# Attention inside a fused cross-attention and expert kernel: probabilities and folded values as float16 pairs

## The chip, the cores and the metric

The kernel runs on one core of a Trainium2 chip. The metric is the device time of one execution in microseconds (us), lower is better. A core has TensorE (PE) for matrix products, VectorE (DVE), ScalarE (ACT) and GpSimd (POOL) for elementwise work, and SyncE (SP), which here only issues transfers. The engines run side by side, each its own list of instructions in order, and meet through semaphores.

## The reference

Four sequences of 512 tokens with 256 features attend to 64 context rows each, then pass a mixture of eight experts with two chosen for each token:

```python
x = x + tanh(g_xattn) * xattn(layernorm(x), ctx, Wq, Wk, Wv, Wo, bo)
x = x + tanh(g_ffn)  * ffn(layernorm(x), ...)
# xattn: 16 heads of 64
q, k, v = patch @ Wq, ctx @ Wk, ctx @ Wv
attn = softmax(q k^T / 8)           # over 64 context rows, for each head
out = (attn v) @ Wo + bo
# ffn: out = 0.5 gelu(x @ shared_W + b) + sum over the 2 best experts of w_e (gelu(x @ W1[e] + b1) @ W2[e] + b2), then a layernorm
```

All inputs and outputs are float32.

## The kernel before, in words

**Preparation (0 to 53 us).** The context side is small, so it is folded once. For each sequence and head the query weights are folded with the keys into `A16` (features x 64 context rows, float16 high and low halves), and the values with the output weights into `VO` (64 context rows x 256 output features, float32). With 16 heads, `VO` for one sequence is eight blocks of 128 rows x 256. The preparation is a list of 45 groups; TensorE fills one of eight PSUM banks for each group (`claim(n)` waits until group n - 8 has been evicted), and ScalarE or VectorE copies it out (`evac(n)` in the streams of both). The last 16 groups, n from `VO0` = 29 to 44, make `VO`: here odd groups are evicted by ScalarE (line 627) and even ones by VectorE (line 803). The groups that make `A16` are evicted by both: ScalarE writes the high half (line 617), then VectorE writes the rounded-off rest (line 793). `split_group(n)` says which groups these are. Among its evictions, after every fourth group, ScalarE has a `split_high`: it waits for a quarter of an expert's weights in the `stage` buffer (two slots), writes its float16 high half (line 286) and scales the slot (line 287). GpSimd then subtracts (line 294), and only then SyncE fetches the next quarter into that slot.

**Attention (53 to 195 us).** 16 tiles of 128 tokens, one for each step, in a software pipeline over `step(g, u)` with i = 2g + u from 0 to 17. Steps 0 to 3 and 12 to 17 are written out, 4 to 11 are a hardware loop of two turns. In step i:

- TensorE makes the first half of the scores of tile i (4 + 2 products, lines 1203 and 1207), transposes the probabilities of tile i - 1 in two halves (line 1223), makes the second half of the scores, transposes the normed input of tile i + 1 (line 1157) and the normed output of tile i - 2 (line 1239), and then multiplies the eight transposed blocks of probabilities of tile i - 1 with the eight blocks of `VO` into `O_ps` (line 1247). The router's product for tile i - 2 closes the step (line 1256).
- VectorE subtracts the row maxima for each half of the scores (`shift`: lines 858 and 861), makes the low half of the next transposed input (line 844), sums the exponentials and inverts the sums (875, 879, twice), then adds `O_ps` times tanh(g) to `X` for tile i - 1 (line 883) and takes its statistics (887, 891).
- ScalarE evicts both halves of the transposed probabilities (line 666), norms tile i - 2 (671), exponentiates (675, 687), evicts two small transposes (603, 683), splits a quarter of an expert's weights (286, 287), and norms the input of tile i + 2 (597).
- GpSimd divides the exponentials by their sums (line 487, two halves), makes the inverse deviation for tile i - 1 (494, 498, 502), takes the low half of the split quarter (294) and adds two biases to `X` (509, 482).

The probabilities after line 487 lie in `E`, their transposes in PSUM (`PT_ps`) and then in `PT` (float32).

**Routing and experts (195 to 534 us).** The router's results for all tiles are sorted into 39 expert tiles; each is gathered, goes through two products in float16 halves (lines 1332, 1344, 1348), and is added back. This part begins when the router's product of the last tile is there, and the change touches one wait in it (line 1179, of the shared expert's product).

The order of every engine's work is the order in which the code is written; no planner stands behind it.

## Time and profile before

| | us |
|---|---|
| median of 3 runs | 538.21 |
| lowest and highest | 536.66 and 538.3 |
| the profiled execution | 536.22 |
| its span, first to last instruction | 534.5 |
| TensorE busy | 466.5 |
| VectorE busy | 333.7 |
| ScalarE busy | 303.9 |
| GpSimd busy | 273.4 |

The profile records one execution. The span lies 1.7 us under that execution's own time, and the execution 2.0 us under the median of the runs. The mean granted TensorE clock was 0.938 of the full 2.4 GHz.

### The profile page before, as it was taken

The page shows a single profiled execution, that of the slowest core. Times are in us where ns is not written, and L with a number is a line of the kernel's source. Part 1 is how long each engine was busy: PE and PEld are TensorE (multiplying, and loading weights), DVE is VectorE, ACT ScalarE, POOL GpSimd, SP SyncE. Part 2 cuts the span into 40 slices and gives each one's busy share as a digit, 9 for nine tenths or more (in the row PEclk, how much of TensorE's full clock was granted, in tenths as well). Part 3 has the DMA queues.
Part 4 walks back from the last instruction along what each step waited for, and adds up shares of the span by engine and source line. Part 5 has one row for each costly group of instructions (what it writes and reads, how often), then busy time and mean ns, then how long its engine had stood idle before and what let it go on. Part 6 is the DMA issues. An engine that isn't in the chain of part 4 may idle for free.

```text
span 534.5 us, 10396 instructions
## 1 busy us (share of the span) xinstructions
PE 466.5 (87%) x2544; PEld 302.6 (57%) x2545; DVE 333.7 (62%) x768; ACT 303.9 (57%) x689; POOL 273.4 (51%) x262
## 2 busy tenths in 40 slices
PE   4898889999999989988999999999999999998000
PEld 4776467777777755545555555555555555554000
DVE  0786757767777449816656666666666666666283
ACT  1698677667677637124545656565656565555040
POOL 4547778778788865512333333333434343342163
PEclk9999989999999995679999999999999999999655
DMA  6944333233233235141222222222222222222423
GB/s 249 370 138 151 104 114 107 83 109 95 91 109 118 89 130 157 39 148 29 43 41 29 41 40 45 39 41 39 39 39 39 39 39 39 39 40 31 132 76 118
DMA packets 35260, 46.23 MB, mean 86 GB/s; under 512 B 3298, under 2 KB 30755, under 8 KB 35107
## 3 DMA queue, kind: packets, MB, share of 16 engines
q1 hardware_dynamic: 26064, 33.82, 19.0%
q0 software_dynamic: 7536, 10.36, 12.0%
q10 hardware_dynamic: 1634, 1.75, 1.1%
q8 instruction: 12, 0.20, 0.1%
q14 instruction: 14, 0.11, 0.1%
HBM read 32.29 MB, written 11.53 MB: 82 GB/s over the span
## 4 chain that ended last, share of the span: by engine, by line
PE 68%; DVE 10%; DMA 7%; ACT 5%; POOL 4%; issue 4%; POOLq 0%; SPq 0%; ACTq 0%; DVEq 0%
PE PS L1332 18%; PE PS L1344 12%; PE PS L1247 9%; PE PS L1322 7%; PE PS L1348 6%; PE PS L1203 4%; DMA AT<-xn_rows,gslot 2%; DMA stage<-L_ffn_W 2%; PE PS L1207 2%; PE PS L1223 2%; PE PS L1301 2%; PE PS L1121 2%; DVE AT L968 2%; POOL WE L294 1%; DMA AT<-acc_rows 1%
## 5 line engine op out<-in xcount | busy, mean ns | idle before, releaser
L737 ACT ACTIVATE AT<-PS,b1T 128x128 f32<-128x128 f32 x312 | 88.6, 366 | 93.9 <-PE PS L1322 93.9
L1332 PE MATMUL PS<-WE,R 128*128 x468 | 108.9, 383 | 0.0
L562 POOL DMA_INDIRECT acc_rows<-AT,sslot x39 | 61.9, 1586 | 88.2 <-DVE AT L1039 88.2
L1011 DVE SCALAR_TENSOR_TENSOR AT<-AT 128x512 f16<-128x512 f32 x78 | 54.0, 692 | 84.4 <-ACT AT L742 84.4
L1344 PE MATMUL PS<-WE,AT 128*128 x312 | 103.7, 379 | 3.2 <-ACT AT L742 1.8
L1348 PE MATMUL PS<-WE,AT 128*128 x312 | 85.1, 273 | 0.4 <-DVE AT L1011 0.2
L541 POOL DMA_INDIRECT AT<-xn_rows,gslot x39 | 38.6, 990 | 90.4 <-DVE gslot L985 80.6
L294 POOL TENSOR_TENSOR WE<-stage,WE 128x1024 f16<-128x1024 f32 (+1 forms) x32 | 69.6, 2180 | 21.3 <-ACT stage L287 20.7
L1332 PEld LDWEIGHTS PS<-WE,R 128*128 128x128 f16 x468 | 46.2, 99 | 48.0 <-issue 2.2
L1247 PE MATMUL PS<-WE,AT 128*128 128x256 f32 (+1 forms) x256 | 60.1, 389 | 0.0
L1022 DVE COPY AT<-PS 128x512 f32<-128x512 f32 x78 | 50.1, 683 | 5.6 <-PE PS L1332 5.6
L1247 PEld LDWEIGHTS PS<-WE,AT 128*128 128x128 f32 x256 | 48.5, 195 | 6.8 <-ACT AT L666 0.2
L742 ACT ACTIVATE AT<-AT 128x512 f16<-128x512 f32 x78 | 49.1, 629 | 2.5
L1344 PEld LDWEIGHTS PS<-WE,AT 128*128 128x128 f16 x312 | 30.5, 98 | 33.6 <-issue 4.8
L1322 PE MATMUL PS<-ident,AT 128*128 128x128 f32 x312 | 42.2, 278 | 3.0 <-issue 2.9
L1322 PEld LDWEIGHTS PS<-ident,AT 128*128 128x128 f32 x312 | 33.9, 141 | 15.0 <-issue 13.7
L286 ACT ACTIVATE WE<-stage 128x1024 f16<-128x1024 f32 (+1 forms) x32 | 33.7, 1053 | 7.1 <-DMA stage<-L_ffn_W 6.9
L487 POOL TENSOR_TENSOR AT<-AT,rinv 128x512 f32<-128x512 f32 x32 | 32.7, 1043 | 6.3 <-DVE rinv L879 6.3
L1348 PEld LDWEIGHTS PS<-WE,AT 128*128 128x128 f16 x312 | 30.5, 98 | 7.9 <-DVE AT L1011 1.2
L1203 PE MATMUL PS<-WE,BUF 128*128 128x512 f16 (+1 forms) x128 | 32.8, 378 | 1.7 <-ACT BUF L603 0.9
L287 ACT ACTIVATE stage<-stage 128x1024 f32<-128x1024 f32 x32 | 33.5, 1047 | 0.0
L858 DVE TENSOR_REDUCE mx<-PS 128x8 f32<-128x512 f32 x32 | 22.1, 690 | 16.2 <-PE PS L1207 15.6
(166 smaller groups left out, 694.8 us busy)
## 6 DMA issues: line engine op xcount, KB each, us to landing
stage<-L_ffn_W SPq DMA_DIRECT2D x30, 512.0 KB, 3.5
X<-x SPq DMA_DIRECT2D x4, 512.0 KB, 12.8
xn_rows<-BUF SPq DMA_DIRECT2D x16, 128.0 KB, 1.7
XR<-BUF SPq DMA_DIRECT2D x16, 128.0 KB, 2.0
acc_rows<-XR SPq DMA_DIRECT2D x4, 512.0 KB, 3.2
AT<-acc_rows SPq DMA_DIRECT2D x4, 512.0 KB, 6.9
out<-X SPq DMA_DIRECT2D x4, 512.0 KB, 2.9
WE<-L_xattn_Wk SPq DMA_DIRECT2D x2, 512.0 KB, 6.9
```

Of the source, the lines that this page charges most:

```text
L294: pool.tensor_tensor(at(W16[:, :, 1, :], k), stage[:, s, :], at(W16[:, :, 0, :], k), ALU.subtract).then_inc(pool_lo, 1)
L562: pool.indirect_dma_start(acc_dram, bass.IndirectOffsetOnAxis(ap=scol[s], axis=0), ys[:, s, :], None, compute_op=ALU.add).then_inc(sc[s], 16)
L737: m = act.activation(g32[:, j, :], PS[:, 2 + h, P * (j % 4):P * (j % 4 + 1)], ACT.Gelu, bias=b1T[:, bass.ds(e * HC + j, 1)], scale=1 / W_S ...
L742: act.activation(g16[:, 0, 4 * h:4 * h + 4, :].rearrange("p j n -> p (j n)"), g32[:, 4 * h:4 * h + 4, :].rearrange("p j n -> p (j n)"), AC ...
L1011: dve.scalar_tensor_tensor(g16[:, 1, part, :].rearrange("p j n -> p (j n)"), g32[:, part, :].rearrange("p j n -> p (j n)"), H_SCALE, g16[: ...
L1022: dve.tensor_copy(h32[:, BANK * h:BANK * (h + 1)], PS[:, h, :]).then_inc(h_ready, 1)
L1203: pe.matmul(S_ps[h], xnT16[u][:, HIGH, c, :], a, start=(c == 0 and w == HIGH), stop=False)
L1247: m = pe.matmul(O_ps, PT[:, v, j, :], at(VO[:, :, j, :], b), start=(j == 0), stop=(j == JC - 1))
L1322: m = pe.transpose(PS[:, 2 + h, P * j:P * (j + 1)], h32[:, c0:c0 + P], ident[:, :])
L1332: m = pe.matmul(PS[:, h, :], xsT16[:, a, c, :], wp, start=(n == 0 and a == HIGH), stop=(n == 3))
L1344: pe.matmul(PS[:, 4, :].rearrange("p (a n) -> p a n", a=2), g16[:, HIGH, j, :], w, start=(j == 0), stop=False, skip_group_check=True)
L1348: m = pe.matmul(PS[:, 4, 0:D], g16[:, LOW, j, :], w[:, 0, :], start=False, stop=(j == HC - 1), skip_group_check=True)
```

## The change

`VO` and `PT` are kept as float16 high and low halves in the bytes that held float32. The high half is the scaled value in float16, the low half is what that rounding left off. The product of line 1247 becomes three float16 products into the same sum: high x high, low x high and high x low. The groups from 29 on become split groups. The low half of the transposed probabilities is a new VectorE operation between `shift(0)` and `shift(1)`, two for each step. The scales (64 x 16) are taken back in the operand of line 883, which is made by a new operation of one column on GpSimd.

```diff
--- before.py
+++ after.py
@@ -42,6 +42,8 @@
 A_SCALE = 64.0
+P_SCALE = 64.0
+VO_SCALE = 16.0
 ACC_SCALE = 2.0
@@ -77,7 +79,7 @@
         A16 = W16e[:, B:2 * B, 0:DC]
-        VO = WE[:, B:2 * B, half:].rearrange("p b (j n) -> p b j n", j=JC)
+        VO16 = WE[:, B:2 * B, half:].bitcast(f16).rearrange("p b (j w n) -> p b j w n", j=JC, w=2)
         stage = sb("stage", [P, 2, QW])
@@ -92,7 +94,7 @@
         E = AT[:, 0:2 * HID].rearrange("p (s n) -> p s n", s=2)
-        PT = AT[:, 2 * HID:].rearrange("p (s j n) -> p s j n", s=2, j=JC)
+        PT16 = AT[:, 2 * HID:].bitcast(f16).rearrange("p (s w j n) -> p s w j n", s=2, w=2, j=JC)
         OH_lo = AT[:, 0:2048].bitcast(f16).rearrange("p (n m) -> p n m", m=P)
@@ -142,6 +144,7 @@
         tg = sb("tg", [P, 2])
+        tgs = sb("tgs", [P, 1])
         b1T = sb("b1T", [P, EXPERTS * HC])
@@ -200,6 +203,7 @@
             sem(n) for n in "mx_ready shifted sum_ready rinv_ready x2_ready st2_ready mv2_ready".split()]
+        pTl_ready, tgs_ready = sem("pTl_ready"), sem("tgs_ready")
         p_ready, bo_added, ve2_ready, pow2_ready, rstd2_ready = [
@@ -316,7 +320,7 @@
 
-            return A0 <= n < VT0
+            return A0 <= n < VT0 or n >= VO0
 
@@ -453,6 +457,7 @@
             pool.wait_ge(ld_small, 16 * 6)
+            pool.tensor_scalar(tgs[:, :], tg[:, 0:1], 1 / (P_SCALE * VO_SCALE), None, ALU.mult).then_inc(tgs_ready, 1)
             pool.tensor_scalar(bo_bc[:, :], bo_bc[:, :], tg[:, 0:1], None, ALU.mult).then_inc(bo_ready, 1)
@@ -624,7 +629,8 @@
                     b, j = divmod(2 * (n - VO0), JC)
-                    m = act.activation(VO[:, b, j:j + 2, :].rearrange("p j n -> p (j n)"), bank, ACT.Copy)
+                    m = act.activation(VO16[:, b, j:j + 2, 0, :], bank.rearrange("p (j n) -> p j n", j=2), ACT.Copy,
+                                       scale=VO_SCALE)
                 m.then_inc(pre_act, 1)
@@ -663,8 +669,8 @@
                         wait(act, o_mm, i - 2)
-                        act.activation(PT[:, v, 4 * h:4 * h + 4, :].rearrange("p j n -> p (j n)"), PT_ps[h],
-                                       ACT.Copy).then_inc(pT_ready, 1)
+                        act.activation(PT16[:, v, 0, 4 * h:4 * h + 4, :].rearrange("p j n -> p (j n)"), PT_ps[h],
+                                       ACT.Copy, scale=P_SCALE).then_inc(pT_ready, 1)
                 if not static or i >= 2:
@@ -800,7 +806,8 @@
                     b, j = divmod(2 * (n - VO0), JC)
-                    m = dve.tensor_copy(VO[:, b, j:j + 2, :].rearrange("p j n -> p (j n)"), bank)
+                    m = dve.scalar_tensor_tensor(VO16[:, b, j:j + 2, 1, :], bank.rearrange("p (j n) -> p j n", j=2),
+                                                 VO_SCALE, VO16[:, b, j:j + 2, 0, :], ALU.mult, ALU.subtract)
                 m.then_inc(pre_dve, 1)
@@ -836,7 +843,7 @@
                     row_means(1)
-            dve.wait_ge(tanh_ready, 1)
+            dve.wait_ge(tgs_ready, 1)
 
@@ -864,6 +871,13 @@
                     shift(0)
+                if not static or 1 <= i <= TILES:
+                    for h in range(2):
+                        wait(dve, pT_ready, 2 * i - 2 + h + 1)
+                        rows = slice(4 * h, 4 * h + 4)
+                        dve.scalar_tensor_tensor(PT16[:, v, 1, rows, :].rearrange("p j n -> p (j n)"), PT_ps[h],
+                                                 P_SCALE, PT16[:, v, 0, rows, :].rearrange("p j n -> p (j n)"),
+                                                 ALU.mult, ALU.subtract).then_inc(pTl_ready, 1)
                 if not static or i < TILES:
@@ -880,7 +894,7 @@
                     wait(dve, bo_added, i)
-                    dve.scalar_tensor_tensor(at(X, i - 1), O_ps, tg[:, 0:1], at(X, i - 1), ALU.mult, ALU.add
+                    dve.scalar_tensor_tensor(at(X, i - 1), O_ps, tgs[:, :], at(X, i - 1), ALU.mult, ALU.add
                                              ).then_inc(x2_ready, 1)
@@ -1159,7 +1173,7 @@
                 if n == X_GROUP:
-                    pe.wait_ge(pre_act, act_count(GROUPS - 8))
+                    evacuated(pe, GROUPS - 8)
                     transpose_x(0, 0)
@@ -1176,7 +1190,7 @@
                 elif t in (4, 6):
-                    pe.wait_ge(pT_ready, 2 * TILES)
+                    pe.wait_ge(pTl_ready, 2 * TILES)
                 elif t % 2 == 0:
@@ -1217,7 +1231,7 @@
                         wait(pe, p_ready, 2 * i - 2 + h + 1)
-                        wait(pe, pT_ready, 2 * i - 4 + h + 1)
+                        wait(pe, pTl_ready, 2 * i - 4 + h + 1)
                         for j in range(4):
@@ -1244,7 +1258,11 @@
                             wait(pe, pT_ready, 2 * i - 2 + j // 4 + 1)
-                        m = pe.matmul(O_ps, PT[:, v, j, :], at(VO[:, :, j, :], b), start=(j == 0),
+                            wait(pe, pTl_ready, 2 * i - 2 + j // 4 + 1)
+                        high = at(VO16[:, :, j, HIGH, :], b)
+                        pe.matmul(O_ps, PT16[:, v, HIGH, j, :], high, start=(j == 0), stop=False)
+                        pe.matmul(O_ps, PT16[:, v, LOW, j, :], high, start=False, stop=False)
+                        m = pe.matmul(O_ps, PT16[:, v, HIGH, j, :], at(VO16[:, :, j, LOW, :], b), start=False,
                                       stop=(j == JC - 1))
```

## Rows read from the trace of the kernel before

**Rows 1.** The page's first part: busy time, share of the span, instructions.

```profile
PE 466.5 (87%) x2544; PEld 302.6 (57%) x2545; DVE 333.7 (62%) x768; ACT 303.9 (57%) x689; POOL 273.4 (51%) x262
```

**Rows 2.** The windows: busy us of each engine, granted clock, DMA share, GB/s.

```profile
70.00:72.00 2.00, 0.50 (x3) 0.26 (x4) 0.96 (x2) 2.00 (x5) 2.00 (x2) 1.00 0.00 0
72.00:74.00 2.00, 2.00 (x7) 1.70 (x8) 1.25 (x4) 1.47 (x4) 1.68 (x2) 0.60 0.90 299
...
90.00:98.00 8.00, 8.00 (x46) 5.99 (x45) 5.79 (x13) 5.63 (x11) 5.78 (x8) 1.00 0.31 99
```

**Rows 3.** The chain that ended last, attention: start us, us, what.

```profile
72.38 5.14 PE PS L1247 x16
...
81.78 3.46 PE PS L1247 x16
...
105.65 3.47 PE PS L1247 x16
...
109.27 0.49 DVE X L883
...
113.85 3.50 PE PS L1247 x16
...
153.70 3.46 PE PS L1247 x16
...
169.13 3.46 PE PS L1247 x16
```

**Rows 4.** The timeline of VectorE, step 10: start us, us, line, [idle before].

```profile
137.28 0.69 DVE L858 TENSOR_REDUCE mx<-PS 128x8 f32<-128x512 f32 x1 [0.66 <-PE PS L1207]
138.09 0.69 DVE L861 TENSOR_TENSOR AT<-PS,mx 128x512 f32<-128x512 f32 x1
138.70 0.42 DVE L844 TENSOR_TENSOR BUF<-PS,BUF 128x256 f16<-128x256 f32 x1
...
139.74 0.20 DVE L879 RECIPROCAL rinv<-rsum 128x8 f32<-128x8 f32 x1
...
140.53 0.20 DVE L879 RECIPROCAL rinv<-rsum 128x8 f32<-128x8 f32 x1
141.53 0.48 DVE L883 SCALAR_TENSOR_TENSOR X<-PS,tg,X 128x256 f32 x1 [0.79 <-PE PS L1247]
...
142.84 0.18 DVE L891 BATCH_NORM_AGGREGATE mv<-st 128x2 f32<-128x6 f32 x1 [0.24 <-DVE st L887]
143.06 0.69 DVE L858 TENSOR_REDUCE mx<-PS 128x8 f32<-128x512 f32 x1
```

**Rows 5.** The timeline of VectorE, the same two operations in a written-out step.

```profile
172.63 0.48 DVE L883 SCALAR_TENSOR_TENSOR X<-PS,tg,X 128x256 f32<-128x256 f32 x1 [0.53 <-PE PS L1247]
...
173.61 0.18 DVE L891 BATCH_NORM_AGGREGATE mv<-st 128x2 f32<-128x6 f32 x1
```

**Rows 6.** The timeline of ScalarE and VectorE, the eviction of transposed probabilities, step 10.

```profile
135.63 1.08 ACT L666 ACTIVATE AT<-PS 128x512 f32<-128x512 f32 x2 [1.77 <-PE PS L1223]
...
135.93 0.69 DVE L861 TENSOR_TENSOR AT<-PS,mx 128x512 f32<-128x512 f32 x1
```

**Rows 7.** The timeline of TensorE among the experts: float16 products back to back.

```profile
330.38 0.27 PE L1348 MATMUL PS<-WE,AT 128*128 x1
330.38 0.10 PEld L1344 LDWEIGHTS PS<-WE,AT 128*128 128x128 f16 x1
330.49 0.38 PE L1344 MATMUL PS<-WE,AT 128*128 x1
```

**Rows 8.** The timeline of GpSimd, one written-out step from end to end.

```profile
173.88 0.22 POOL L494 TENSOR_SCALAR ve<-mv 128x1 f32<-128x1 f32 x1 [0.44 <-DVE mv L891]
...
178.78 2.04 POOL L487 TENSOR_TENSOR AT<-AT,rinv 128x512 f32<-128x512 f32 x2 [0.21 <-DVE rinv L879]
```

**Rows 9.** Line 617, all its instructions: ns, shortest/median/longest.

```profile
L617 ACT ACTIVATE WE<-PS x16: 577/628/693, 19.4 to 32.7; 128x512 f16<-128x512 f32 x16
```

**Rows 10.** The timeline of ScalarE at the end of the preparation.

```profile
41.94 1.06 ACT L286 ACTIVATE WE<-stage 128x1024 f16<-128x1024 f32 x1 [0.74 <-DMA stage<-L_ffn_W]
...
45.74 1.06 ACT L286 ACTIVATE WE<-stage 128x1024 f16<-128x1024 f32 x1 [0.82 <-DMA stage<-L_ffn_W]
...
52.13 0.37 ACT L603 ACTIVATE BUF<-PS 128x256 f16<-128x256 f32 x1
```

## The prediction

> **What bounds the kernel now.** I read the page's busy times first, then the windows over the attention, the chain of waits there, and then the timelines of single steps. TensorE is the busiest engine at 87% of the span [rows 1], and in the loop of the attention it is busy for the whole of a window at the full clock, with VectorE at 5.79 of 8 us [rows 2]. The chain tells two regimes apart [rows 3]. The product of line 1247 (I call it O) starts at 81.78 for step 3 and at 153.70 for step 12: nine steps, 71.92 us, 7.99 each. From 153.70 to 169.13, two written-out steps, it is 7.72 each, TensorE alone: 3.46 for O and 4.26 for all else. In the loop the chain also goes round: O from 105.65 ends at 109.12, VectorE adds it at 109.27, statistics, GpSimd's power and ScalarE's norm follow, and the next O starts only at 113.85. That is 4.73 us of latency plus 3.47 of O, 8.20. Most steps miss that by 0.2. So O sits in both bounds, and a shorter O can shorten a step until another engine takes over.
>
> **The product.** Removed per step: eight float32 products of 256 columns, 3.46 us. Added: 24 float16 products of 256 columns. The same form stands among the experts: one of 256 columns starts at 330.38 and the next product at 330.49, and the weight load of 0.10 us issued for it lies under it [rows 7]. So 0.11 each, 24 x 0.11 = 2.64, saved 0.82. Bounds: 0.107 (256 columns at 2.4 GHz) gives 2.57; if load and product ran one after the other (0.10 + 0.11) it would be 5.0 and the step would grow; the row shows them side by side, so I take 2.64. TensorE's step becomes 7.72 - 0.82 = 6.9, the latency round 8.20 - 0.83 = 7.4.
>
> **The new low halves on VectorE.** Two operations of 128 x 512 per step, one input in PSUM. Every such operation in rows 4 has a duration of 0.69. What counts is start to start: line 861 to the next is 0.61 (138.09 to 138.70), with a wait on the operation before it is 0.81 (137.28 to 138.09) [rows 4]. I take 0.65, bounds 0.61 and 0.81. They wait for ScalarE's eviction: its two halves end at about 136.2 and 136.7, and `shift(0)` ends at 136.62 [rows 6], so the first low half starts nearly at once and the second finds its input. Queued behind them on VectorE are `shift(1)`, the low transposed input, the sums and line 883; ScalarE's second exponential and GpSimd's division wait for those. Now VectorE idles 0.66 before `shift(1)` and 0.79 before line 883 [rows 4]; both idle times are filled.
>
> One VectorE step in the loop, start to start, with no idle [rows 4]: 858 to 861 0.81; 861 to the next 0.61; two lows 1.30; the second half 0.81 and 0.61; line 844 to the first inversion 1.04 (138.70 to 139.74); to the second inversion 0.79; that to line 883 about 0.17, its own 0.20 less the overlap; 883 to 891 1.31; 891 to the next step 0.22. Sum 7.67, so 7.7. That is above TensorE's 6.9 and the round of 7.4: **VectorE becomes the bound**, and a step goes from 7.99 to 7.7, not to 7.2.
>
> The Trainium skill ("VectorE: DVE Perf Modes", The DRAIN you can't avoid) says that the next VectorE operation does not start until the pipe of the one before is empty, with exceptions described further down. Taken strictly, each low would cost its 0.69 and a step 7.75, which is 0.6 us more over the attention; the trace disagrees for this pair of operations, which start 0.61 apart.
>
> In written-out steps the waits are cheaper: 883 to 891 takes 0.98 instead of 1.31 [rows 4, 5], and 858 to 861 is similarly shorter, so 7.67 - 0.33 - 0.16 = 7.2. GpSimd's own step there goes from 173.88 to 180.82 and can then begin again, 7.1 with a gap [rows 8]: it is just under. I take 7.2 against 7.72.
>
> - Steps 3 to 11: nine times (7.99 - 7.7) = **-2.6**. Bounds: -4.5 with a step at 7.5, and 0 with lows at 0.81 (7.67 + 0.32 = 7.99).
> - Three written-out steps from 153.70: 3 x 0.5 = **-1.5**, bounds -2.2 (TensorE's 6.9 plus jitter) and -0.6.
> - The step with the last scores has no line 844 and TensorE waits in it: **-0.3**, bounds 0 and -0.7.
> - The last O, which the router and then everything behind it wait for: **-0.8**.
>
> **Start-up of the attention.** O of step 2 takes 5.14 instead of 3.46 [rows 3], at a granted clock of 0.60 in that window, after two microseconds in which TensorE was busy for 0.50 [rows 2]. A shorter O is worth about 5.14 x 0.24 = 1.2 here. The low halves of steps 1 and 2 push VectorE by 1.3 each, but step 1 waits anyway for quarters of weights behind ScalarE's splitting. Net **-0.9**; bounds -2 (no half clock this time) and +1.5 (the lows come through in full in both steps, less the shorter O).
>
> **The end of the preparation.** ScalarE evicted eight of the last 16 groups and now evicts all: eight more of 128 x 512 into float16. Alone the same form takes 0.58 to 0.69 [rows 9]; one behind the other overlap to about 0.53. 8 x 0.53 = 4.2. Its order also holds the splits, and there it waits for a transfer for 0.74 and 0.82 us [rows 10]: 1.5 of the 4.2 fill that. ScalarE's last item, the eviction of the first transposed input at 52.13 [rows 10], comes 2.7 later. The scores of tile 0 need it. VectorE's evictions grow from eight copies to 16 operations of the same 0.69, but they come one behind each ScalarE eviction and have the splits to catch up; it ends about 0.7 after ScalarE, as before. TensorE's bank claims now wait for VectorE's low half; they are eight groups behind, and covered. Charge **+2.7**; bounds +1 (ScalarE catches up while TensorE waits) and +5.5 (eight at 0.69 and no idle filled). Everything after it hangs on it, the quarters of step 0 too, so nothing gives it back.
>
> **Parts at nothing.** Scaling within ScalarE's copies: the same instruction. The new one-column operation on GpSimd, some 0.2 us (as line 494 [rows 8]), in the preparation ahead of work that is needed tens of microseconds later. Line 883 with another scalar: the same form. The wait of line 1179 on the low half: VectorE has no scores left to shift by then, and it ends before TensorE's O, which needs it anyway. No transfer is added or moved. Routing and experts are as before.
>
> **Sum.** 2.7 - 0.9 - 2.6 - 1.5 - 0.3 - 0.8 = -3.4. The profiled execution would go from 536.22 to 532.8 (span 534.5 to 531.1). That execution lies 2.0 under the median of the runs, so against the median it is 538.2 - 3.4 = 534.8. The expected gain of 16 x 0.82 = 13 us on TensorE is thus mostly not there.
>
> **Rivals.**
>
> 1. *VectorE eats all of it: no change.* If each low half costs 0.81, with a wait in front as at 858 to 861, the loop's step stays at 7.99 and the written-out one is 7.5. Sum: 2.7 - 0.9 - 0 - 0.6 - 0.8 = +0.4, near 538.4. For it: the idle time on VectorE in a step is 0.66 + 0.79 = 1.45 and two lows at 0.69 are 1.4. Against it: the waits in question are fulfilled before VectorE gets there, and such pairs run 0.61 apart.
>
> 2. *The clock falls: slower.* TensorE idles 0.8 us in each 7.7 in the forecast, and near the end of the preparation it gets two gaps of about 2.4 us each (waiting for ScalarE's norm, which now stands behind four more evictions, and for the first transposed input, the 2.7 of above). The drop to half clock at 72 us came after a gap of that size, 69.5 to 71.9 [rows 2]. At half clock the first scores cost 1.3 more, their transposes and the second tile's scores 1.5; and where it happens within the loop too, one O more costs 2.6. One event in the preparation and two in the loop: 2.8 + 5.2 = +8 against the forecast, 542; one event alone, 537.6. It decides from the point where idle time in the loop lies in one piece and not in three. For it: the row. Against it: in the window from 70 to 72, with TensorE busy a quarter of it, the clock was still 1.00 [rows 2], and no gap of the forecast's loop is over 0.8 us.
>
> 3. *VectorE isn't the bound: the product's gain arrives.* If starts on VectorE are closer than I count and the round of 7.4 decides, a step is 7.3: nine times 0.7 is 6.3, three times 0.8 is 2.4, and 2.7 - 0.9 - 6.3 - 2.4 - 0.3 - 0.8 = -8.0, 530.2. Against it: the sum of 7.67 is made of measured starts, and only 0.17 of it is estimated.
>
> **How the numbers follow.** Forecast 0.55, with its own range 532.5 to 537. Rival 1 0.21, rival 2 0.16, rival 3 0.08. 0.3% of 538.2 is 1.6 us, about what a measurement of this kernel can tell from no change: faster means under 536.6, slower over 539.8. Faster: 0.50 of the forecast's 0.55, 0.08 of rival 3, 0.03 of rivals 1 and 2: 0.61. Same: 0.05 from the forecast, 0.14 of rival 1 and 0.02 of rival 2: 0.21. Slower: the rest, 0.18. The range 531.0 to 540.0 leaves out most of rival 3 and the dear half of rival 2, about 0.17.
>
> **What would show it.** In the profile after: line 1247 with 24 products in about 2.64 us for each step; VectorE in the loop with nearly no idle before line 858 and line 883, and the chain of waits through the attention on VectorE instead of TensorE; VectorE about 7.4 busy of 8 us; steps 7.7 apart in the loop and 7.2 after it; the first scores near 55.3 instead of 52.65. I am wrong if TensorE still has no idle time in the loop, if the steps are 8.0 apart or under 7.4, if the first scores start before 54, or if a granted clock under 1.00 shows between 80 and 180 us.

## The result, and the profile after

The changed kernel took 530.44 us (median of 4 runs, 529.65 to 531.74), the kernel before 537.43 beside it (535.42 to 538.3). The ratio is 0.9889, with a 95% interval of 0.9861 to 0.9917: 6.0 us faster, 4.5 to 7.5. A second measurement with more runs gave 0.9888 (0.9859 to 0.9916). The forecast was 3.4 us faster. Direction and mechanism were right, and the size was about half of what came: 530.44 lies just under the stated range of 531.0 to 540.0, while the ratio applied to the 538.21 that the forecast started from gives 532.2, inside it. (That 530.44 lies beside the 530.2 of the third rival is chance: the rival stands for 8.0 us less and steps of 7.3, and neither came.)

The first part of the page after, beside [rows 1]:

```profile
PE 450.2 (85%) x2672; PEld 288.2 (55%) x2673; DVE 353.6 (67%) x808; ACT 308.1 (58%) x697; POOL 275.0 (52%) x263
```

TensorE has 16.3 us less work and VectorE 19.9 us more. So the kernel is faster by 6 us although more work was added than taken away: much of VectorE's new work went into its idle time.

The same window as in [rows 2], kernel after (busy us of PE, PEld, DVE, ACT, POOL, then granted clock, DMA share, GB/s):

```profile
90.00:98.00 8.00, 7.74 (x57) 5.52 (x57) 7.30 (x16) 6.23 (x12) 6.74 (x9) 1.00 0.32 98
```

TensorE is no longer full, and VectorE has gone from 5.79 to 7.30 of 8 us. The chain of waits of the page says the same (shares of the span by engine, before and after):

```profile
PE 68%; DVE 10%; DMA 7%; ACT 5%; POOL 4%; issue 4%; POOLq 0%; SPq 0%; ACTq 0%; DVEq 0%
...
PE 54%; DVE 20%; DMA 7%; POOL 6%; issue 6%; ACT 5%; DVEq 0%; POOLq 0%; SPq 0%; ACTq 0%
```

In the loop it is starker. From 98 to 138 us the chain of the kernel before lies on TensorE for 35.8 of 40 us. That of the changed kernel has no piece on TensorE, ScalarE or GpSimd in this window: 29.7 us are VectorE's operations, and the rest is time in which VectorE waited for nothing that the profile shows. One whole step of VectorE in the loop, after, from one first `shift` to the next; it answers [rows 4]:

```profile
140.17 0.69 DVE L865 TENSOR_REDUCE mx<-PS 128x8 f32<-128x512 f32 x1
140.98 0.69 DVE L868 TENSOR_TENSOR AT<-PS,mx 128x512 f32<-128x512 f32 x1
141.59 1.28 DVE L878 SCALAR_TENSOR_TENSOR AT<-PS,AT 128x512 f16<-128x512 f32 x2
142.79 0.68 DVE L865 TENSOR_REDUCE mx<-PS 128x8 f32<-128x512 f32 x1
143.59 0.69 DVE L868 TENSOR_TENSOR AT<-PS,mx 128x512 f32<-128x512 f32 x1
144.20 0.41 DVE L851 TENSOR_TENSOR BUF<-PS,BUF 128x256 f16<-128x256 f32 x1
144.53 0.68 DVE L889 TENSOR_REDUCE rsum<-AT 128x8 f32<-128x512 f32 x1
145.24 0.20 DVE L893 RECIPROCAL rinv<-rsum 128x8 f32<-128x8 f32 x1
145.36 0.63 DVE L889 TENSOR_REDUCE rsum<-AT 128x8 f32<-128x512 f32 x1
146.03 0.20 DVE L893 RECIPROCAL rinv<-rsum 128x8 f32<-128x8 f32 x1
146.23 0.48 DVE L897 SCALAR_TENSOR_TENSOR X<-PS,tgs,X 128x256 f32 x1
146.87 0.43 DVE L901 BATCH_NORM_STATS2 st<-X 128x6 f32 x1 [0.16 <-DVE X L897]
147.48 0.18 DVE L905 BATCH_NORM_AGGREGATE mv<-st 128x2 f32<-128x6 f32 x1 [0.18 <-DVE st L901]
147.67 0.69 DVE L865 TENSOR_REDUCE mx<-PS 128x8 f32<-128x512 f32 x1
```

No idle time is left that another engine ended: the 0.66 before the second maxima and the 0.79 before the addition to `X` of [rows 4] are gone. 147.67 - 140.17 = 7.50 is VectorE's own list. Line 878 (the low halves, two in a row) takes the place from 141.59 to 142.79: 0.60 each from start to start.

The product after, first blocks of one step on TensorE (high x high, low x high, high x low):

```profile
142.89 0.27 PE L1263 MATMUL PS<-WE,AT 128*128 x1
142.90 0.10 PEld L1264 LDWEIGHTS PS<-WE,AT 128*128 128x128 f16 x1
...
143.00 0.27 PE L1264 MATMUL PS<-WE,AT 128*128 x1
...
143.11 0.27 PE L1265 MATMUL PS<-WE,AT 128*128 x1
...
143.22 0.27 PE L1263 MATMUL PS<-WE,AT 128*128 x1
```

0.11 each with the weight load under the product before it, as in [rows 7]. From the first of the 24 to the router's product behind them it is 2.62.

**Where the 6.4 us between the two profiles went.** The addition of tile k to `X` (line 883 before, 897 after) marks the end of each step's product; tiles are counted from 0. From these marks:

| stretch | before | after | difference | forecast |
|---|---|---|---|---|
| start to the first `shift` | 54.14 | 57.35 | +3.2 | +2.7 |
| first `shift` to the addition of tile 2 | 31.14 | 28.86 | -2.3 | -0.9 |
| nine steps, tile 2 to tile 11 | 71.91 | 67.58 | -4.3 | -2.6 |
| tile 11 to tile 15, last product included | 30.18 | 27.21 | -3.0 | -2.6 |
| sum, at the addition of tile 15 | 187.37 | 181.00 | -6.4 | -3.4 |

From there to the end it is 347.1 before and 346.9 after. That stretch varies by itself: over the profiles of this study it was 342.2 to 348.3. So the marks within the attention tell more than the totals.

These rows rest on one profile each. In a second profile of the changed kernel, tile 11 to tile 15 took 28.9 instead of 27.2, because the granted clock fell once near its end (shown with the experiments on the clock); the stretches up to tile 11 were the same within 0.1.

### The profile page after: what moved, and what is told of

The parts are those of the page before. It is cut to its first block, busy times and chain, and to the rows that moved or that the text cites. A ratio compares the mean times of both kernels' runs of the same rounds, so it can differ in the third digit from the quotient of the medians.

```text
span 527.9 us, 10790 instructions
## 1 busy us (share of the span) xinstructions
PE 450.2 (85%) x2672; PEld 288.2 (55%) x2673; DVE 353.6 (67%) x808; ACT 308.1 (58%) x697; POOL 275.0 (52%) x263
## 3 DMA queue, kind: packets, MB, share of 16 engines
q0 software_dynamic: 7536, 10.36, 12.2%
## 4 chain that ended last, share of the span: by engine, by line
PE 54%; DVE 20%; DMA 7%; POOL 6%; issue 6%; ACT 5%; DVEq 0%; POOLq 0%; SPq 0%; ACTq 0%
PE PS L1350 18%; PE PS L1362 13%; PE PS L1340 7%; PE PS L1366 6%; DVE mx L865 3%; DVE rsum L889 2%; DVE AT L878 2%; DMA stage<-L_ffn_W 2%; PE PS L1198 2%; POOL WE L298 2%; PE PS L1135 2%; DMA acc_rows<-AT,sslot 2%; PE PS L1319 2%; DVE AT L982 2%; POOL AT L492 1%
## 5 line engine op out<-in xcount | busy, mean ns | idle before, releaser
L298 POOL TENSOR_TENSOR WE<-stage,WE 128x1024 f16<-128x1024 f32 (+1 forms) x32 | 69.6, 2180 | 19.7 <-ACT stage L291 19.3
L1263 PE MATMUL PS<-WE,AT 128*128 (+1 forms) x128 | 34.9, 273 | 0.8 <-DVE AT L878 0.8
L1264 PE MATMUL PS<-WE,AT 128*128 (+1 forms) x128 | 34.9, 273 | 0.0
L1265 PE MATMUL PS<-WE,AT 128*128 (+1 forms) x128 | 34.9, 273 | 0.0
## 6 DMA issues: line engine op xcount, KB each, us to landing
X<-x SPq DMA_DIRECT2D x4, 512.0 KB, 12.8
```

Source lines behind the costliest of these rows:

```text
L298: pool.tensor_tensor(at(W16[:, :, 1, :], k), stage[:, s, :], at(W16[:, :, 0, :], k), ALU.subtract).then_inc(pool_lo, 1)
```

## The experiments

Theory A: VectorE's own work bounds a step of the loop after the change, so the new low halves cost only what is over the idle time, and TensorE's saved time is mostly idle. Rival B: the product, or the latency from one product to the next, is still the bound.

### The low halves left out

```diff
-                if not static or 1 <= i <= TILES:
-                    for h in range(2):
-                        wait(dve, pT_ready, 2 * i - 2 + h + 1)
-                        dve.scalar_tensor_tensor(PT16[:, v, 1, ...], ...).then_inc(pTl_ready, 1)
...
-                        pe.matmul(O_ps, PT16[:, v, LOW, j, :], high, start=False, stop=False)
+                        pe.matmul(O_ps, PT16[:, v, HIGH, j, :], high, start=False, stop=False)
```

The waits on the low halves become waits on ScalarE's evictions. High x high enters the sum twice and low x high is missing, so what is handed to the router is not the same; the marks within the attention do not depend on it.

> The changed kernel without the two low-half operations per step on VectorE; the low x high product reads the high half again, so the count and size of the products stay 24. Theory A (VectorE's own work of 7.5 us is what bounds a step now): the step in the loop falls from 7.44 to the next bound, 7.3 (round of latency: 4.7 from one product's end to the next product, plus 2.64) or 7.1 (GpSimd), and the start-up gains about 1; total 2 to 4 us under the changed kernel, near 527.5. Rival B (the product or the latency behind it still bounds): nothing in the loop, within 1 us of the changed kernel's 530.4.

Measured: 528.23 us, ratio 0.9868 (0.9833 to 0.9903) to the kernel before, against 0.9889 of the changed kernel: 1 us where 2 to 4 were expected, with intervals that overlap. The marks are clear: in the loop the step is 7.13 (mean of eight, tile 3 to tile 11) instead of 7.53. The windows of this kernel:

```profile
74.00:76.00 2.00, 0.44 (x2) 0.20 (x2) 1.03 (x2) 2.00 (x5) 2.00 (x2) 1.00 0.00 0
76.00:78.00 2.00, 1.40 (x7) 1.10 (x8) 0.63 (x2) 2.00 (x6) 1.80 (x2) 0.53 0.82 258
98.00:138.00 40.00, 39.75 (x295) 29.34 (x293) 31.94 (x68) 32.41 (x58) 36.99 (x45) 1.00 0.33 106
```

In the third row TensorE is full again (39.75 of 40) and VectorE idles. The next bound is TensorE, at 7.13: 38.8 of the 40 us of the chain in this window lie on it. So the low halves cost the loop 0.4 a step, not their 1.2. The first two rows show one reason why so little of it is in this profile's total: here the clock fell to 0.53 in the start-up, and tile 0 to tile 1 took 10.94 where the changed kernel took 8.74. The clock had also fallen before, to 0.50 from 56 to 58, during the first scores, and the distance from the first folded values to the first `shift` was 22.6 instead of 20.9.

### The low halves alone

The kernel before with two such operations a step whose result goes nowhere, in the same place, with the waits of the change.

```diff
                     shift(0)
+                if not static or 1 <= i <= TILES:
+                    for h in range(2):
+                        wait(dve, pT_ready, 2 * i - 2 + h + 1)
+                        dve.scalar_tensor_tensor(low16[h], PT_ps[h], 1.0, PT[:, v, ...], ALU.mult, ALU.subtract
+                                                 ).then_inc(pTl_ready, 1)
```

> The kernel before, float32 product and float32 transposes kept, with two operations of the same form and place as the low halves added on VectorE (their results go nowhere), and the same waits. Theory A (the low halves mostly fill VectorE's idle time, 1.45 us a step before): steps stay near 8.0, and the whole is 0 to 2 us over the kernel before. Rival B (the low halves lie in the chain from the scores to the product): each costs its 0.6, 1.2 a step, 16 steps, 15 to 19 us over.

Measured: 534.96 us, ratio 0.9979 (0.9955 to 1.0003): no cost in the total. Steps in the loop 7.99, as before (7.98). Two rows of VectorE's timeline in this kernel:

```profile
116.63 0.48 DVE L891 SCALAR_TENSOR_TENSOR X<-PS,tg,X 128x256 f32 x1 [0.66 <-PE PS L1256]
...
118.44 0.69 DVE L860 TENSOR_REDUCE mx<-PS 128x8 f32<-128x512 f32 x1 [0.38 <-PE PS L1215]
```

Even with 1.2 us more work VectorE still waits for the float32 product. This is theory A from the other side: beside a product of 3.46 the low halves are free in the loop.

### The low halves twice

```diff
+                        dve.scalar_tensor_tensor(spare[h], PT_ps[h], P_SCALE, PT16[:, v, 0, ...], ...)
                         dve.scalar_tensor_tensor(PT16[:, v, 1, ...], PT_ps[h], P_SCALE, PT16[:, v, 0, ...], ...)
```

> The changed kernel with each low-half operation done twice. Theory A (VectorE is the bound of every step): 1.2 us more for each step with scores, steps of 8.7 in the loop, 15 to 19 us over the changed kernel, near 547. Rival B (VectorE has slack in the step): the first part is hidden, steps under 8.2, and less than 10 us over.

Measured: 547.74 us, ratio 1.0204 (1.015 to 1.0257). By the ratios that is 16.9 us over the changed kernel, as expected. Steps in the loop 8.68, so 1.15 over the changed kernel's 7.53. VectorE's timeline:

```profile
109.29 0.68 DVE L879 SCALAR_TENSOR_TENSOR R<-PS,AT 128x512 f16<-128x512 f32 x1
109.89 0.68 DVE L882 SCALAR_TENSOR_TENSOR AT<-PS,AT 128x512 f16<-128x512 f32 x1
110.49 0.68 DVE L879 SCALAR_TENSOR_TENSOR spare<-PS,AT 128x512 f16<-128x512 f32 x1
111.09 0.68 DVE L882 SCALAR_TENSOR_TENSOR AT<-PS,AT 128x512 f16<-128x512 f32 x1
111.68 0.68 DVE L866 TENSOR_REDUCE mx<-PS 128x8 f32<-128x512 f32 x1
```

Four in 2.39: the price of one is 0.60, and 1.15 of the 1.20 added arrives in the step. Rival B is out.

### Two products instead of three

```diff
-                        pe.matmul(O_ps, PT16[:, v, LOW, j, :], high, start=False, stop=False)
```

The term low x high is missing from the sum here.

> The changed kernel with two products per block instead of three (low x high left out; VectorE still makes the low half). TensorE's step gets 0.87 shorter, 6.0. Theory A (VectorE bounds the loop, GpSimd the written-out steps): steps stay 7.5 and 6.9; only the last product counts, and some of the start-up: 1 to 2 us under the changed kernel. Rival B (the product is still in the bound): 0.5 to 0.87 for each step, 8 to 14 us.

Measured: 529.86 us, ratio 0.9883 (0.9833 to 0.9934): the same as the changed kernel, where 1 to 2 us under it were expected for the last product; the interval is too wide to exclude them. Steps 7.53 in the loop, as before the edit, then 6.85, 6.82 and 6.49 (6.85, 6.88 and 6.78 before it). The last step took 7.78 instead of 6.70 in this profile: the granted clock fell to 0.50 between 178 and 180 us. The windows of this kernel:

```profile
90.00:150.00 60.00, 55.34 (x355) 35.56 (x354) 54.34 (x113) 46.95 (x81) 52.48 (x65) 1.00 0.31 106
```

and of the changed kernel, the same window:

```profile
90.00:150.00 60.00, 57.96 (x417) 41.67 (x418) 54.35 (x113) 46.34 (x81) 52.47 (x65) 1.00 0.33 106
```

TensorE does less, VectorE is at 54.34 and 54.35, and nothing comes of it. A cheaper product is worth nothing in the loop.

### The folded values evicted once

```diff
-            return A0 <= n < VT0 or n >= VO0
+            return A0 <= n < VT0
...
-                    m = dve.scalar_tensor_tensor(VO16[:, b, j:j + 2, 1, :], bank..., VO_SCALE, VO16[:, b, j:j + 2, 0, :], ...)
+                    m = dve.tensor_scalar(VO16[:, b, j:j + 2, 0, :], bank..., VO_SCALE, None, ALU.mult)
```

The third product reads the high half again, so there are still 24; the term high x low is missing from the sum.

> The changed kernel with the folded values evicted once each, odd groups by ScalarE and even ones by VectorE as before the change; the third product reads the high half of the folded values. Theory A (the second eviction puts the first scores about 2.1 us later, and nothing gives it back): 2 us under the changed kernel, 528.3. Rival B (the first scores hang on the transfers of weights): within 0.7 us of 530.4. My forecast had 2.7 for this term.

Measured: 527.89 us, ratio 0.985 (0.9819 to 0.988), 2.1 us under the changed kernel by the ratios, as expected, with intervals that just overlap. To set aside how late the weights come in, I count from the first product that makes folded values to the first `shift`: 18.7 before, 20.9 after (20.5 in a second profile of it), 19.3 here. So the second eviction costs 1.8 to 2.2 at the front; this edit undoes 1.2 to 1.6 of it, and why this version stays 0.6 over the kernel before is open.

### ScalarE's split moved behind its evictions

```diff
-                if n >= SPLIT_FROM and (n - SPLIT_FROM) % 4 == 0 and (n - SPLIT_FROM) // 4 < QUARTERS * EARLY:
+                if n >= SPLIT_FROM and (n - SPLIT_FROM) % 4 == 0 and (n - SPLIT_FROM) // 4 < QUARTERS * EARLY - 1:
...
             xT_evac(0, 0)
+            split_high(act, QUARTERS * EARLY - 1, 1)
```

> The changed kernel with ScalarE's split of quarter 7 moved from between the last evictions to behind the first transposed input, where ScalarE idles 3.2 us waiting for the first shift. Theory A (the first scores wait for ScalarE's queue): first scores 1.9 us earlier; the quarter behind it is fetched later, and takes some of it back: 1 to 1.9 us faster than the changed kernel. Rival B (the chain of weight quarters through stage, ScalarE, GpSimd and the transfer sets the start-up): 0, or up to 0.6 slower.

Measured: 527.77 us, ratio 0.9881 (0.9856 to 0.9906), the changed kernel beside it 528.56 and 0.9888 (0.9859 to 0.9916). The first `shift` is at 56.08 against 57.38 beside it, and at tile 2 there is 0.8 left (85.46 against 86.28). In the time, the ratios differ by 0.4 us, less than the 1 to 1.9 that theory A expected, and well inside the intervals: inconclusive by itself. What it shows is in the profile: the distance from the first folded values to the first `shift` is 19.4, 1.1 to 1.5 less than in the changed kernel, so the first scores do wait for ScalarE's queue.

### VectorE's order in the step

VectorE's part of the step as it stands after the edit (`largest_of` and `subtract` are the two halves of `shift`):

```python
                 if not static or i < TILES:
                     largest_of(0)
                     subtract(0)
                 if lows:
                     low_half(0)
                 if not static or i < TILES:
                     largest_of(1)
                 if lows:
                     low_half(1)
                 if not static or i < TILES:
                     subtract(1)
```

> The changed kernel with VectorE's order in a step changed: low half 0, maxima of the second half of the scores, low half 1, then the subtraction of those maxima, so that the second low half stands between the two operations that wait on one another. Theory A (the step in the loop is VectorE's sum of start-to-start times, and the wait of 0.8 instead of 0.6 between maxima and subtraction is part of it): the step in the loop falls by 0.15 to 0.2, eight of them, 1.2 to 1.6 us in all, nothing in the written-out steps, where GpSimd's 6.88 bounds. Rival B (another engine is as tight in the loop): under 0.5 us.

Measured: 526.95 us, ratio 0.9853 (0.9827 to 0.9879), 1.9 us under the changed kernel by the ratios, with overlapping intervals. Steps in the loop 7.38 instead of 7.53 (1.2 us in eight). Of the written-out ones one took 7.22 instead of 6.88, so that tile 11 to tile 15 took 27.7 instead of 27.2; nothing was gained there. VectorE's timeline:

```profile
126.84 0.68 DVE L865 TENSOR_REDUCE mx<-PS 128x8 f32<-128x512 f32 x1
127.44 0.68 DVE L879 SCALAR_TENSOR_TENSOR AT<-PS,AT 128x512 f16<-128x512 f32 x1
128.04 0.68 DVE L872 TENSOR_TENSOR AT<-PS,mx 128x512 f32<-128x512 f32 x1
```

With another operation between them, maxima and subtraction are no longer 0.80 but 0.60 + 0.60 apart, and the 0.2 of waiting is filled. VectorE is then no longer the only bound: from 98 to 138 us the chain lies on TensorE for 19.2 us and on VectorE's operations for 12.2.

### Written-out steps

```diff
-            for i in range(4):
-                step(i // 2, i % 2)
-            with eng.Fori(1, A_PEEL_END // 4) as pair:
...
+            for i in range(TILES + 2):
+                step(i // 2, i % 2)
```

> The changed kernel with all 18 attention steps written out and no hardware loop. Theory A (VectorE's sum in the loop is 0.65 over the written-out one because waits with a value from a register and loop addresses cost 0.1 to 0.2 each; written out, GpSimd's 6.88 bounds): steps 4 to 11 fall from 7.53 to 6.9, 5 us under the changed kernel, 523.5. Rival B (the longer program costs instruction fetches, or the loop steps are slow for another reason): under 1 us gained, or slower.

Measured: 523.3 us, ratio 0.9769 (0.9732 to 0.9805). By the ratios that is 6.4 us under the changed kernel, where 5 were expected. Steps 6.99 instead of 7.53, in turns of 7.07 and 6.91, so 4.3 in the eight. This window answers to that of the changed kernel above:

```profile
90.00:150.00 60.00, 60.00 (x453) 45.30 (x451) 57.72 (x122) 49.76 (x87) 56.26 (x68) 1.00 0.35 114
```

TensorE is full again, VectorE at 57.72 and GpSimd at 56.26 of 60: three engines within 7%. From 98 to 138 us the whole chain lies on TensorE, so the bound is TensorE and not GpSimd, which the expectation named. What left VectorE's list can be read from start to start, in the loop and written out: maxima to subtraction 0.80 and 0.72 (twice), the last inversion to the addition 0.20 and 0.12, the addition to the statistics 0.64 and 0.49, and these to the next operation 0.61 and 0.46. Together that is 0.54, the whole difference of the steps. Not every operation that waits is slower in the loop: the sums to their inversion are 0.69 in both, and the two low halves start 0.60 apart in both. Which part of the loop costs the time (the waits with a value from a register, or the addresses) was not taken apart.

The same edit on the kernel before:

> The kernel before with all 18 attention steps written out. There a written-out step is 7.72 and one in the loop 7.98, so theory A says 8 x 0.26 = 2 us under the kernel before, less than half of what the changed kernel gains from the same edit. Rival B: under 0.5 us or slower.

Measured: 529.9 us, ratio 0.9902 (0.9863 to 0.994). The steps do what was expected, 7.72 for 7.98, 2.1 us in eight. The total gained 5.2 (3.2 to 7.3), more than that; 1.9 of it shows in the start-up of the profiles (below), and the rest is within the interval. The windows of this kernel:

```profile
70.00:72.00 2.00, 0.50 (x3) 0.26 (x4) 1.13 (x2) 2.00 (x5) 2.00 (x2) 1.00 0.00 0
72.00:74.00 2.00, 2.00 (x11) 1.79 (x12) 1.25 (x4) 1.47 (x4) 1.85 (x2) 1.00 0.84 251
90.00:150.00 60.00, 60.00 (x345) 46.16 (x344) 44.22 (x93) 44.03 (x79) 51.15 (x63) 1.00 0.31 102
```

With both written out, the whole chain from 98 to 138 us lies on TensorE in each, and the change is worth 0.73 a step (7.72 to 6.99), near the 0.82 that the product saves.

Both edits that helped, together:

> The changed kernel, all steps written out and ScalarE's split of quarter 7 behind the first transposed input. If both edits hold: 5 us from the steps and 0.8 from the start-up, near 522.5 where the kernel before has 536, a ratio of 0.977. If the written-out steps wait for weight quarters, no better than the one with only the steps written out.

Measured: 522.05 us (521.54 to 522.68), ratio 0.9758 (0.9726 to 0.979): the fastest of the study, 13 us under the kernel before. The later split adds 1.3 at the median, within the intervals.

### Is the start-up a matter of the clock?

In the kernel before, 2 us with TensorE busy for 0.50 preceded a fall of the clock, and the product of step 2 took 5.14 [rows 2, 3]. In the changed kernel the same two windows are

```profile
70.00:72.00 2.00, 1.62 (x12) 0.92 (x10) 1.90 (x6) 1.62 (x2) 1.83 (x4) 1.00 0.25 89
72.00:74.00 2.00, 1.62 (x10) 0.66 (x7) 0.46 (x1) 2.00 (x4) 1.90 (x3) 1.00 0.00 0
```

with no fall. I filled the gap of the kernel before with products that nobody reads:

```diff
+                if static and i == 2:
+                    for n in range(8):
+                        pe.matmul(PS[:, 7, :], xnT16[u][:, HIGH, 0, :], A16[:, 0, 0, HIGH, 0:BANK], start=True, stop=True)
                 if not static or i + 1 < TILES:
                     transpose_x(i + 1, v)
```

> The kernel before with eight more products of 512 columns in step 2 on TensorE, 1.7 us into a bank that nobody reads, in the gap after the second half of the scores (69.3 to 71.9 us). Theory C (O of step 2 took 5.14 us because the clock fell after that gap, and a busier TensorE keeps it): the clock stays at 1.00, O takes 3.46, and the kernel is 1.5 us faster than before in spite of the added work. Rival (the 5.14 has another cause, or the clock falls anyway): no gain, 0 to 1 us slower.

Measured: 534.05 us, ratio 0.9991 (0.9974 to 1.0009): no difference, where theory C expected 1.5 us. In its profile the clock stayed at 1.00 and the product was back at its full pace (3.62 in the timeline, 3.46 in the chain of waits, where [rows 3] had 5.14):

```profile
70.27 1.89 PE L1229 MATMUL PS<-WE,BUF 128*128 128x512 f16 x8
...
72.84 3.62 PE L1251 MATMUL PS<-WE,AT 128*128 128x256 f32 x16
```

Tile 0 to tile 1 took 9.48 instead of 11.45. But the written-out kernel before, with no filler and the same 0.50 of busy time from 70 to 72, kept its clock too, and took 9.58. So the fall comes in some executions and not in others. And the changed kernel in the version without low halves had it. The second profile of the changed kernel had 8.43 in that stretch, at the full clock:

> The changed kernel once more, beside the next three and the kernel before on the same chip. Ratio to the kernel before 0.988 to 0.989. If the start-up gain is a matter of TensorE's clock (theory C), its profile again shows a granted clock of 1.00 through the attention and 8.7 us between the first two additions of line 897.

Measured: 528.56 us beside 534.5, ratio 0.9888. The clock was at 1.00 in every window from 64 to 84, and the loop step 7.53 again. But it did not stay up through the attention, as the expectation had it. The windows at the end, first of the profile of the result, then of this one:

```profile
174.00:176.00 2.00, 1.22 (x10) 0.90 (x10) 1.33 (x5) 1.85 (x3) 1.92 (x3) 1.00 0.75 244
178.00:180.00 2.00, 2.00 (x20) 1.81 (x19) 0.00 (x0) 1.63 (x3) 1.81 (x2) 1.00 0.19 66
...
174.00:176.00 2.00, 1.22 (x10) 0.89 (x9) 1.40 (x5) 1.85 (x3) 1.92 (x3) 1.00 0.52 160
178.00:180.00 2.00, 2.00 (x9) 1.41 (x9) 0.00 (x0) 0.71 (x2) 1.89 (x2) 0.50 0.19 66
```

The same kernel with the same 1.22 us of TensorE's work before it kept its clock in one execution and fell to 0.50 in the other (0.86 and 0.79 in the windows beside). The step from tile 14 to tile 15, with the last product, took 8.38 instead of 6.70: 1.7 us.

The end of the preparation is another such place. Four variants of the changed kernel (without low halves, low halves twice, VectorE's new order, written out) have granted clocks of 0.50 to 0.52 in one window of 2 us between 50 and 60, after one or both of TensorE's two gaps of about 2 us there. The changed kernel has the same gaps (2.19 and 2.09 before 50.63 and 55.72), but both profiles of the changed kernel itself and the four other variants kept 1.00, and so did the four profiles of kernels with the float32 product, whose second gap is shorter (0.79 in the kernel before). Four of ten against none of four hints that the longer gaps matter; it does not show it.

## Why the prediction was right or wrong

**VectorE becomes the bound: right.** TensorE idles, VectorE's list runs without an idle gap, more work on it arrives nearly in full (1.15 of 1.20 a step) and less work on TensorE brings nothing in the loop. The rival "VectorE isn't the bound" is out. So is "VectorE eats all of it": the low halves start 0.60 apart, not 0.81. (Two sums of the rivals are slightly off: 538.2 + 0.4 is 538.6 and not 538.4, and 534.8 + 8 is 542.8 and not 542. Nothing hangs on it.)

**The product, 2.64: right.** 24 at 0.11; by the starts 2.62.

**A step in the loop, 7.7: this term was mis-sized; it is 7.50.** By the forecast's own list against the timeline after: the two lows 1.20 for 1.30; lines 897 to 905 1.25 for 1.31; 905 to the next 0.19 for 0.22; the operation before line 897 0.20 for 0.17. All else is the same to 0.01. That is 0.17, and rounding 7.67 up to 7.7 gave 0.03 more. Over the nine steps of that row, whose mean was 7.51, it is 1.7 us, which is the difference between -2.6 and -4.3. The largest part, 0.10 of the 0.20, is the choice of 0.65 for a low half, "bounds 0.61 and 0.81": the neighbour in rows 4 ran at 0.61 and I moved off it towards the middle, without a row that said so. The rest is the rounding and small differences in the addition and its statistics. The rule of the Trainium skill ("VectorE: DVE Perf Modes", The DRAIN you can't avoid), taken strictly and without the exception that it names, would have priced a low at its 0.69; the runs have 0.60, so the measurement decides against the strict reading.

**Written-out steps, 7.2: mis-sized, and the bound was another engine.** Steps from tile 11 to 14 took 6.85, 6.88 and 6.78. The forecast had VectorE bound them at 7.2, with GpSimd "just under" at 7.1. The chain of waits of the changed kernel lies on GpSimd:

```profile
162.14 0.23 POOL ve L499
...
162.45 0.56 POOL rs L503
...
163.38 2.09 POOL WE L298
165.47 0.68 POOL X L514
166.15 0.69 POOL X L487
...
166.89 1.82 POOL AT L492 x2
```

From 162.14 to the next such step at 169.02 it is 6.88. I had added a gap to the 6.94 of [rows 8], though 6.94 held one already. The last two terms (-0.3 and -0.8) belong to this stretch: -2.6 in all forecast, -3.0 measured in the pair of profiles. With the fall of the clock in the second profile of the changed kernel it is -1.3.

**The end of the preparation, +2.7: somewhat too dear.** 2.2 by the distance from the first folded values to the first `shift`, and 1.8 with the second profile; another 1.0 of the pair of profiles is that this first product itself started at 36.41 instead of 35.44. No edit of the change lies ahead of it but the one-column operation on GpSimd, and it moved between 35.44 and 37.04 over the profiles. The mechanism, ScalarE's longer queue, is shown by the eviction left out and by the split moved away.

**The start-up, -0.9: between the two readings, for a wrong reason.** Between the two profiles it is -2.3. But 1.9 of that is the fall of the clock in this execution of the kernel before, which leaves -0.4 for the change. With the clock up, the kernel before (with the filler, and written out) needs 9.5 to 9.6 from tile 0 to tile 1, the changed one 8.4 to 8.7. The forecast took one execution's 5.14 for the kernel's. The low halves of step 1 are hidden only in part, where it had argued that waits for weights hide them: from the first `shift` to the addition of tile 0 it is 12.0 before, 12.8 in the kernel before with the low halves added, and 12.7 after, and the chain of waits of the changed kernel goes through them:

```profile
65.03 0.49 ACT AT L672
...
65.54 1.29 DVE AT L878 x2
66.83 0.61 DVE mx L865
```

**The clock falls: not in the loop, but at both ends of the attention, in some executions.** In no profile of the study was the clock under 1.00 from 80 to 176 us, in spite of TensorE's idle time in the changed kernel (2.04 us in the window from 90 to 150, about 0.3 a step), nor was it in the profile of the result up to 180. In the second profile of the changed kernel it was 0.50 from 178 to 180, which by the forecast's own sign ("a granted clock under 1.00 shows between 80 and 180 us") speaks for rival 2. There the event is worth 1.7 us; rival 2 had priced one at 2.6 to 2.8, and its place in the preparation was right for four variants. That the profile of the result shows no such event is luck, and how often the timed runs have one is open.

**The sum.** The pair of profiles differs by 6.4, of which 1.9 is that clock and -1.0 the late start: 5.5 for the change itself. The second profile of the changed kernel reaches tile 15 at 182.75, 4.6 before the kernel before; less 1.9, plus the 1.7 of its own clock and the 1.4 of its late start, that is 5.8. The timed 6.0 (4.5 to 7.5) agrees with both.

## What to carry to other kernels

When an engine that was full is relieved by moving work to one that idles, the gain is the old step minus the new engine's whole list of start-to-start times, waits included; add that list up from the timeline, take the nearest neighbour's spacing as it is, and do not pad it. Then look at what that list holds besides work: here the hardware loop made up 0.5 of 7.5 us on VectorE, and writing the steps out was worth as much as the change, and more after it than before it per step (0.54 and 0.27). Compare marks inside a stage and not only totals when a kernel has a long stretch that varies by itself, and ask a second profile before a one-off event such as a clock fall is put into a sum.

## What the runs showed of the hardware that I had not expected

- Equal conditions did not give equal clocks: with TensorE busy for 0.50 us between 70 and 72, the granted clock after it was 0.60 in one profile of the kernel before and 1.00 in its written-out version; and two executions of the changed kernel, each with 1.22 us from 174 to 176, had 1.00 and 0.50 four microseconds later.
- A dependent pair on VectorE (maxima and their subtraction) is 0.80 to 0.82 apart in most steps of the loop, 0.73 in a few, and 0.69 to 0.73 written out, and an independent one 0.60 in both, for operations that last 0.68 to 0.69. An operation put between the dependent pair costs 0.60 and takes away the 0.2 of waiting.
- ScalarE wrote the float16 high halves at the pace of the float32 copies: four evictions from 45.07 in 2.07 us, where the kernel before had two from 43.85 in 1.06.
